# A vision tower in one launch on eight cores: normalisations split over two engines, and the end of the masked softmax in another order with fewer filler matmuls

## The chip, the cores and the metric

The kernel runs on all 8 cores of one Trainium2 chip, in one launch. Each core works on its own images with the whole network; the cores exchange nothing. The metric is the device time of the slowest core, in microseconds.

Engines are named as the profile names them: PE is the matmul engine (PEld its weight loads), DVE the VectorE, ACT the ScalarE, POOL the GpSimd, SP the engine that issues DMAs.

## What is computed

The input is 32 images of 3x96x96. A patch embedding makes 37 tokens of 256 numbers for each image. Then come four layers; each is an attention-like part and a feed-forward part, each with a normalisation ahead of it and a residual sum behind it:

```python
def _layernorm(x, axis=-1, eps=1e-05):
    m = jnp.mean(x, axis=axis, keepdims=True)
    v = jnp.var(x, axis=axis, keepdims=True)
    return (x - m) / jnp.sqrt(v + eps)
...
    h = _L0_tok_ref(x, L0_tok_W, L0_tok_b, L0_tok_cls_token, L0_tok_pos_embed)
    h = h + _L0_attn_ref(_layernorm(h, axis=-1), ...)
    h = h + _L0_ffn_ref(_layernorm(h, axis=-1), ...)
    h = h + _L1_attn_ref(_layernorm(h, axis=-1), ...)
    h = h + _L1_ffn_ref(_layernorm(h, axis=-1), ...)
    h = h + _L2_attn_ref(_layernorm(h, axis=-1), ...)
    h = h + _L2_ffn_ref(_layernorm(h, axis=-1), ...)
    h = h + _L3_attn_ref(_layernorm(h, axis=-1), ...)
    h = h + _L3_ffn_ref(_layernorm(h, axis=-1), ...)
    return h
```

Two of the parts hold a softmax attention: layer 1 (8 heads, latent keys and values) and layer 2's feed-forward part, which begins with an attention of its own (16 heads, softmax over the tokens of an image) and goes on with a mixture of experts. The latter part normalises its input a second time, and once more behind its attention. Layer 3's attention part normalises its own output, and its feed-forward part scales tokens by their root of squares. So there are ten places of normalisation in a core's program.

## The kernel before

A core holds 4 images, 148 tokens. They lie in two tiles (`TILES` = 2) of `ROWS` = 74 rows (two images each) and 256 columns: `h` is the stream, `xn` the normalised copy, and `xT` the copy turned for the matmuls (128 rows, `KD` = 2 halves, `COLS` = 148 columns). Every engine has its own program, written out by hand stage after stage; they meet by semaphores only, and each engine works strictly in the order written. Expert weights stream through a ring of four buffers that SP fills ahead.

**Normalise** (class at line 290, ten instances, names ending in `_ln`) has one program for each engine. DVE takes the statistics of both tiles (lines 318 and 321) and adds epsilon (line 323). POOL takes the power of -1/2 (line 362), for both tiles in one small instruction. DVE then subtracts the mean and multiplies by the root, a tile at a time, in one instruction with two per-row scalars (line 339). PE runs filler matmuls meanwhile (line 371, `keep_warm(11)`: products of a zero tile that nobody reads), then turns each tile with two transposes as soon as it is there (lines 375 to 379), and ACT and DVE copy one half each of the result from PSUM to `xT` (lines 392 and 356, or with factors at 388, 390, 352, 354). Two instances take a second root on POOL (line 365): the layer 2 one with `again` multiplies by it in a second pass (line 345), and the `rooted` one of layer 3 multiplies the two roots first (line 335).

**MaskedSoftmax** (class at line 877, instances `l1a_sm` with 4 items and `l2f_sm` with 8) works on items of four heads. For item i: PE makes the scores (lines 907 and 908), DVE subtracts the maximum (914, 918), ACT takes the exponential (924), PE turns the result (`tensor_turn`, 932), ACT keeps it (940), PE mixes the values with it (`tensor_mix`, 952). When the items of a tile are through, DVE divides by the sums (`vector_scale`, 958 and 960), PE turns the mixture (`tensor_turn_mix`, 967), ACT keeps that (973), PE makes the output (`tensor_output`, 983 and, where there is a bias, 986), DVE adds it to the stream (`vector_add`, 991). The items go through as a pipeline: in round i each engine does one step each for items i, i - 2, i - 3 and so on, by the offsets of line 886. After the last item's scores PE runs five more rounds, and each begins with three fillers (line 1005).

## Time and profile before

| | |
|---|---|
| median of 3 runs | 483.73 us (483.56 to 484.07) |
| the profiled execution: its own time | 484.86 us |
| its span on the slowest core (core 6), first to last instruction | 483.1 us |
| spans of cores 0 to 7 | 477.6, 481.2, 477.7, 477.3, 477.6, 479.2, 483.1, 479.5 us |
| mean granted TensorE clock of cores 0 to 7, share of full | 0.986, 0.975, 0.982, 0.980, 0.981, 0.976, 0.972, 0.976 |
| PE busy | 444.3 us, 92% of the span |
| DVE, ACT, POOL busy | 209.8, 188.4, 48.4 us |
| fillers (line 132): PE busy | 51.6 us in 368 instructions, two for each filler |
| HBM read | 47.83 MB, 99 GB/s over the span |
| granted clock in 144 to 150 us, the middle of the softmax of layer 2, core 6 | 1.00, PE busy for 5.18 of 6 us |

The span is the time from a core's first instruction to its last; the run's own time has 1.8 us more around it. Times in the rows are microseconds from the core's first instruction unless marked ns. A filler or any other full-precision matmul stands in the trace as two instructions. The granted clock has two levels, full (1.00) and half (0.50); a stretch with a value between them was partly at either.

### The profile page before, as it was taken

To read this page: it belongs to the slowest core of one execution; us is meant where nothing else is said; L and a number is where in the kernel's file an instruction comes from. 1 tells how busy PE (TensorE), PEld (TensorE's weight loads), DVE (VectorE), ACT (ScalarE), POOL (GpSimd) and SP (SyncE) were. 2 spreads that over 40 slices of the span, in tenths; PEclk is the share of its full clock that TensorE was granted. 3 is DMA by queue.
4 is the path that set the end of the run, shared out by engine and by line. 5 is a ranking of instruction groups with operands and counts; after the bars stand their busy time and mean duration, and the time that the engine had idled before them with its cause. 6 is when DMAs were issued, how large, how long until landed. Compare 5 with 4: busy or idle time off the path is not lost. (4 is left out here: it accounts for less than half of the span.)

```text
span 483.1 us, 8570 instructions; the slowest of 8 cores (477.3 to 483.1 us)
## 1 busy us (share of the span) xinstructions
PE 444.3 (92%) x3374; PEld 401.2 (83%) x3374; DVE 209.8 (43%) x524; ACT 188.4 (39%) x429; POOL 48.4 (10%) x52
## 2 busy tenths in 40 slices
PE   7897989988989999999888879799999999999995
PEld 5655858975868889999877866789999999999995
DVE  1393553546454466324149654544333333233321
ACT  3103031126244243435153202685554645545440
POOL 1081000100040031000005310200000000000000
PEclk8999999899799899999999999799999999999999
DMA  7991098065000005867850000000040413400000
GB/s 215 304 330 46 17 304 294 1 192 184 0 1 1 1 1 180 282 236 245 256 197 1 1 0 1 0 1 1 1 175 1 175 39 138 171 5 1 2 1 13
DMA packets 7231, 48.53 MB, mean 100 GB/s; under 512 B 852, under 2 KB 1384, under 8 KB 1800
## 3 DMA queue, kind: packets, MB, share of 16 engines
q1 hardware_dynamic: 6996, 47.75, 29.6%
q8 instruction: 27, 0.44, 0.4%
q10 hardware_dynamic: 196, 0.24, 0.2%
q14 instruction: 12, 0.10, 0.1%
HBM read 47.83 MB, written 0.15 MB: 99 GB/s over the span
## 5 line engine op out<-in xcount | busy, mean ns | idle before, releaser
L2393 ACT ACTIVATE l3f_hid<-ps,l3f_mean_scale 128x512 f32<-128x512 f32 x64 | 44.3, 692 | 54.2 <-PE ps L2309 54.2
L2319 PE MATMUL ps<-l3f_combT,l3f_hid 128*128 128x37 f32 x512 | 61.4, 278 | 0.0
L2319 PEld LDWEIGHTS ps<-l3f_combT,l3f_hid 128*128 128x128 f32 x512 | 59.8, 192 | 0.0
L132 PE MATMUL ps<-warm 128*128 128x128 f32 x368 | 51.6, 291 | 5.7 <-PEq L93 3.2
L132 PEld LDWEIGHTS ps<-warm 128*128 128x128 f32 x368 | 47.9, 204 | 8.2 <-issue 5.6
L2419 DVE SCALAR_TENSOR_TENSOR l3f_upT<-ps,pack_l3f,l3f_upT 128x148 fp32r<-128x148 f32 x64 | 20.8, 367 | 64.3 <-ACT l3f_upT L2384 64.3
L2285 PE MATMUL ps<-xT,ring 128*128 128x148 f32 x256 | 39.7, 300 | 0.8 <-DVE l3f_upT L2419 0.8
L2329 PE MATMUL ps<-l3f_backT,ring 128*128 128x148 f32 x256 | 38.5, 295 | 0.7 <-DVE l3f_backT L2428 0.7
L2297 PEld LDWEIGHTS ps<-l3f_ident,l3f_upT 128*111 128x111 f32 x256 | 34.9, 177 | 4.4 <-DVE l3f_upT L2419 0.6
L1607 PE MATMUL ps<-xT,ring 128*128 128x148 f32 x256 | 35.4, 299 | 0.9 <-ACT l2m_share L1680 0.9
L2384 ACT ACTIVATE l3f_upT<-ps,pack_l3f 128x296 fp32r<-128x296 f32 x64 | 29.3, 513 | 16.7 <-PE ps L2285 16.7
L2285 PEld LDWEIGHTS ps<-xT,ring 128*128 128x128 f32 x256 | 34.6, 194 | 1.0 <-DVE l3f_upT L2419 1.0
L1607 PEld LDWEIGHTS ps<-xT,ring 128*128 128x128 f32 x256 | 34.3, 198 | 1.1 <-ACT l2m_share L1680 1.1
L2329 PEld LDWEIGHTS ps<-l3f_backT,ring 128*128 128x128 f32 x256 | 33.9, 190 | 0.8 <-issue 0.7
L2297 PE MATMUL ps<-l3f_ident,l3f_upT 128*111 128x128 f32 x256 | 33.3, 252 | 0.5 <-DVE l3f_upT L2419 0.5
L1648 PE MATMUL ps<-l2m_hid,ring 128*128 128x148 f32 x256 | 33.5, 289 | 0.0
L1648 PEld LDWEIGHTS ps<-l2m_hid,ring 128*128 128x128 f32 x256 | 32.6, 190 | 0.2 <-issue 0.2
L1709 DVE TENSOR_TENSOR l2m_hid<-l2m_act_out,l2m_share 128x148 f32<-128x148 f32 x56 | 19.8, 362 | 29.5 <-ACT l2m_act_out L1686 29.2
L2309 PE MATMUL ps<-l3f_up,l3f_to_slots 111*128 111x512 f32 x64 | 31.3, 489 | 0.0
L2370 DVE CAST l3f_up<-ps 111x512 fp32r<-111x512 f32 x32 | 22.0, 686 | 18.2 <-PE ps L2297 18.1
L1686 ACT ACTIVATE l2m_act_out<-ps,pack_l2f 128x148 f32<-128x148 f32 x56 | 20.8, 384 | 16.0 <-PE ps L1607 7.3
L2428 DVE COPY l3f_backT<-ps 128x296 f32<-128x296 f32 x32 | 15.0, 467 | 23.3 <-PE ps L2319 23.3
(443 smaller groups left out, 642.0 us busy)
## 6 DMA issues: line engine op xcount, KB each, us to landing
ring<-in_experts_dram SPq DMA_DIRECT2D x36, 1024.0 KB, 8.8
pack_l2a<-in_pack_l2a_dram SPq DMA_DIRECT2D x1, 1684.0 KB, 21.3
pack_l<-in_pack_l_dram SPq DMA_DIRECT2D x1, 1662.0 KB, 16.4
pack_l3a<-in_pack_l3a_dram SPq DMA_DIRECT2D x1, 1299.0 KB, 11.9
pack_l2f<-in_pack_l2f_dram SPq DMA_DIRECT2D x1, 1072.0 KB, 23.0
pack_l3f<-in_pack_l3f_dram SPq DMA_DIRECT2D x1, 1058.0 KB, 14.1
pack_l0a<-in_pack_l0a_dram SPq DMA_DIRECT2D x1, 1025.0 KB, 10.9
ring<-in_tok_w_dram SPq DMA_DIRECT2D x2, 384.0 KB, 7.3
```

The costliest lines, as they stand in the source:

```text
L132: self.nc.tensor.matmul(self.ps[:, bank, :128], self.warm[:, :], self.warm[:, :], start=True, stop=True)
L1607: mm = self.nc.tensor.matmul(self.raised_in(c), self.w1(e)[:, k, f * 128:(f + 1) * 128], self.m.xT[:, k, :], start=(k == 0), stop=(k == KD ...
L1648: mm = nc.tensor.matmul(back.sums[:, d, :], self.w2(e)[:, f, d * 128:(d + 1) * 128], hid[:, e % 2, f, :], start=False, stop=(e == E - 1 an ...
L1686: nc.scalar.activation(act_out[:, c % 4, :], self.raised_in(c), ACT.Gelu_apprx_tanh, bias=b1[:, e, f:f + 1]).then_inc(S["gelued"], 1)
L2285: mm = nc.tensor.matmul(raised_token(e, f), w1(e)[:, k, f * 128:(f + 1) * 128], m.xT[:, k, :], start=(k == 0), stop=(k == KD - 1))
L2297: mm = nc.tensor.matmul(m.ps[:STACK, 2 + half, q * 128:(q + 1) * 128], upT[:, e % 2, half * KH + q, s, :, :].rearrange("p c t -> p (c t)") ...
L2309: nc.tensor.matmul(m.ps[:, half, :], to_slots[:STACK, e, s, :], up[:, n % 2, half * HALF:(half + 1) * HALF], start=True, stop=True).then_i ...
L2319: mm = nc.tensor.matmul(m.ps[:, 6, f * T:(f + 1) * T], hid[:, n % 2, f * 128:(f + 1) * 128], combT[:, e, s * T:(s + 1) * T], start=True, s ...
L2329: mm = nc.tensor.matmul(back.sums[:, d, :], w2(e)[:, f, d * 128:(d + 1) * 128], backT[:, e % 2, f, :], start=False, stop=(e == E - 1 and f ...
L2370: copy(up[:, n % 2, half * HALF:(half + 1) * HALF], m.ps[:STACK, 2 + half, :]).then_inc(up_kept[half], 1)
L2384: nc.scalar.activation(upT[:, e % 2, f, :, 0:PARTS:2, :], src, ACT.Identity, bias=b1[:, e, f:f + 1]).then_inc(S["high"], 1)
L2393: nc.scalar.activation(hid[:, n % 2, half * HALF:(half + 1) * HALF], m.ps[:, half, :], ACT.Gelu, scale=mean_scale[:, e, s:s + 1]).then_inc ...
```

## The change

In a normalisation, DVE now subtracts the mean from both tiles right behind the statistics (signal `shifted`), while POOL takes the root. When the root is there, DVE multiplies tile 0 by it, and ACT multiplies tile 1 (an activation with a per-row scale, ahead of ACT's copy of `xT`). PE waits for tile 0 on one signal and for tile 1 on another. Where there is a second pass, it is split the same way.

In the masked softmax, the five last rounds of PE are written out: the same steps, in nearly the same order, with one filler ahead of the last item's turning and two ahead of the last output, in place of fifteen. The output of tile 0 moves behind the last item's mixing, and in DVE's program `vector_add` of tile 0 moves behind `vector_scale` of tile 1 (`ADD` = 8). ACT's softmax program is as it was.

```diff
@@ Normalise.vector
+        for t in range(TILES):
+            vector.tensor_scalar(self.tok[:, t, :], self.src[:, t, :], self.mv[:, t, 0:1], None,
+                                 ALU.subtract).then_inc(self.shifted, 1)
         dve.wait_ge(self.inverted, 1)
         if self.rooted:
             dve.wait_ge(self.inverted2, 1)
             vector.tensor_tensor(self.rstd[:, :], self.rstd[:, :], self.rstd2[:, :], ALU.mult).then_inc(self.step, 1)
             dve.wait_ge(self.step, 4)
-        done = 0 if self.again is None else TILES
-        for t in range(TILES):
-            vector.tensor_scalar(self.tok[:, t, :], self.src[:, t, :], self.mv[:, t, 0:1], self.rstd[:, t:t + 1],
-                                 ALU.subtract, ALU.mult).then_inc(self.step if done else self.centred, 1)
+        dve.wait_ge(self.shifted, 1)
+        vector.tensor_scalar(self.tok[:, 0, :], self.tok[:, 0, :], self.rstd[:, 0:1], None, ALU.mult).then_inc(
+            self.centred[0], 1)
         if self.again is not None:
             dve.wait_ge(self.inverted2, 1)
-            for t in range(TILES):
-                dve.wait_ge(self.step, 3 + t + 1)
-                vector.tensor_scalar(self.again[:, t, :], self.tok[:, t, :], self.rstd2[:, t:t + 1], None,
-                                     ALU.mult).then_inc(self.centred, 1)
+            dve.wait_ge(self.centred[0], 1)
+            vector.tensor_scalar(self.again[:, 0, :], self.tok[:, 0, :], self.rstd2[:, 0:1], None, ALU.mult).then_inc(
+                self.centred_again[0], 1)
@@ Normalise.scalar
+        copy = self.nc.scalar.activation
+        act.wait_ge(self.shifted, TILES)
+        act.wait_ge(*((self.step, 4) if self.rooted else (self.inverted, 1)))
+        copy(self.tok[:, 1, :], self.tok[:, 1, :], ACT.Copy, scale=self.rstd[:, 1:2]).then_inc(self.centred[1], 1)
+        if self.again is not None:
+            act.wait_ge(self.inverted2, 1)
+            act.wait_ge(self.centred[1], 1)
+            copy(self.again[:, 1, :], self.tok[:, 1, :], ACT.Copy, scale=self.rstd2[:, 1:2]).then_inc(self.centred_again[1], 1)
@@ MaskedSoftmax
-    TURN, MIX, SCALE, TURN_MIX, OUTPUT, ADD = 2, 3, 3, 4, 5, 6
+    TURN, MIX, SCALE, TURN_MIX, OUTPUT, ADD = 2, 3, 3, 4, 5, 8
...
+        self.tensor_turn(pe, last - 1)
+        self.tensor_mix(pe, last - 2, values)
+        pe.wait_ge(self.shifted, self.items)
+        self.m.keep_warm(1, 0)
+        self.tensor_turn(pe, last)
+        self.tensor_mix(pe, last - 1, values)
+        if self.per_tile - 1 + self.TURN_MIX > last:
+            self.tensor_turn_mix(pe, 0)
+        self.tensor_mix(pe, last, values)
+        self.tensor_output(pe, 0, w, bias)
+        self.tensor_turn_mix(pe, 1)
+        self.m.keep_warm(2, 0)
+        self.tensor_output(pe, 1, w, bias)
```

The program of DVE in the first normalisation (`l0a_ln`) was:

```order
14 L318 BN_STATS l0a_ln_stats<-h 74x6 x2
15 L321 BN_AGGR l0a_ln_mv<-l0a_ln_stats 74x2 x2
16 L323 TENSOR_SCALAR l0a_ln_var<-l0a_ln_mv 74x2
17 L339 TENSOR_SCALAR xn<-h,l0a_ln_mv,l0a_ln_rstd 74x256 x2
18 L356 COPY xT<-ps 128x148
```

It is now as follows; each row `x2` is one instruction for each tile:

```order
14 L320 BN_STATS l0a_ln_stats<-h 74x6 x2
15 L323 BN_AGGR l0a_ln_mv<-l0a_ln_stats 74x2 x2
16 L325 TENSOR_SCALAR l0a_ln_var<-l0a_ln_mv 74x2
17 L335 TENSOR_SCALAR xn<-h,l0a_ln_mv 74x256 x2
18 L343 TENSOR_SCALAR xn<-xn,l0a_ln_rstd 74x256
19 L359 COPY xT<-ps 128x148
```

The two instructions with both scalars have become two with the mean alone, ahead of the wait for the root, and one with the root alone; tile 1's is on ACT.

The program of PE at the end of layer 2's softmax (`l2f_sm`, rows `warm` are the fillers, `l2f_sm_scores` a turning, `l2f_v` a mixing, `l2f_sm_mix` the turning of a mixture, `l2f_sm_mixT` an output) was, up to the last output:

```order
179 L132 MATMUL ps<-warm 128x128 x3
180 L932 MATMUL ps<-ident,l2f_sm_scores 74x74 x4
181 L952 MATMUL ps<-l2f_v,l2f_sm_turnedP 74x17 x4
182 L983 MATMUL ps<-pack_l2f,l2f_sm_mixT 74x256 x2
183 L132 MATMUL ps<-warm 128x128 x3
184 L932 MATMUL ps<-ident,l2f_sm_scores 74x74 x4
185 L952 MATMUL ps<-l2f_v,l2f_sm_turnedP 74x17 x4
186 L132 MATMUL ps<-warm 128x128 x3
187 L952 MATMUL ps<-l2f_v,l2f_sm_turnedP 74x17 x4
188 L132 MATMUL ps<-warm 128x128 x3
189 L967 MATMUL ps<-ident,l2f_sm_mix 128x74 x2
190 L132 MATMUL ps<-warm 128x128 x3
```

And it is now, the last output included:

```order
176 L943 MATMUL ps<-ident,l2f_sm_scores 74x74 x4
177 L963 MATMUL ps<-l2f_v,l2f_sm_turnedP 74x17 x4
178 L132 MATMUL ps<-warm 128x128
179 L943 MATMUL ps<-ident,l2f_sm_scores 74x74 x4
180 L963 MATMUL ps<-l2f_v,l2f_sm_turnedP 74x17 x8
181 L994 MATMUL ps<-pack_l2f,l2f_sm_mixT 74x256 x2
182 L978 MATMUL ps<-ident,l2f_sm_mix 128x74 x2
183 L132 MATMUL ps<-warm 128x128 x2
184 L994 MATMUL ps<-pack_l2f,l2f_sm_mixT 74x256 x2
```

Twelve of the fifteen fillers are gone, and the first output stands behind the mixing of the last two items. The end of layer 1's softmax (`l1a_sm`) differs only in that its first turning of a mixture stands between the last two mixings, before and now, so its order stays and the fillers alone go.

## Rows read from the trace of the kernel before

**Rows 1.** Windows of core 6: us, length, each engine busy (count), clock, DMA share, GB/s
```profile
84.00:87.00 3.00, 2.20 (x20) 1.94 (x21) 1.51 (x7) 0.39 (x2) 0.00 (x0) 1.00 0.00 0
87.00:90.00 3.00, 3.00 (x15) 3.00 (x14) 1.51 (x12) 0.96 (x3) 0.00 (x0) 0.53 0.00 0
156.00:159.00 3.00, 2.96 (x34) 2.77 (x32) 0.68 (x2) 0.41 (x1) 0.00 (x0) 1.00 0.00 0
```

**Rows 2.** Timeline, first normalisation: start, busy, engine, line, [idle <-releaser]
```profile
17.23 0.70 POOL L362 TENSOR_TENSOR l0a_ln_rstd<-l0a_ln_var,minus_half 74x2 f32<-74x2 f32 x1 [14.62 <-DVE l0a_ln_var L323]
17.96 0.73 DVE L339 TENSOR_SCALAR xn<-h,l0a_ln_mv,l0a_ln_rstd 74x256 f32<-74x256 f32 x2 [0.81 <-POOL l0a_ln_rstd L362]
...
19.13 0.29 ACT L392 ACTIVATE xT<-ps 128x148 f32<-128x148 f32 x1 [12.32 <-PE ps L377]
```

**Rows 3.** Line 345, one-scalar form: duration min/median/max ns
```profile
L345 DVE TENSOR_SCALAR l2f_again<-xn,l2f_ln_rstd x2: 342/346/349, 135.4 to 135.6; 74x256 f32<-74x256 f32 x2
```

**Rows 4.** Line 365, the second root on GpSimd, both times
```profile
L365 POOL TENSOR_TENSOR l2f_ln_rstd<-l2f_ln_var,minus_half x1: 835/835/835, 134.5 to 134.5; 74x2 f32<-74x2 f32 x1
L365 POOL TENSOR_TENSOR l3f_ln_rstd<-l3f_ln_var,minus_half x1: 694/694/694, 287.0 to 287.0; 74x2 f32<-74x2 f32 x1
```

**Rows 5.** Groups of ScalarE: count, busy us, mean ns, idle before
```profile
L1366 ACT ACTIVATE l2a_causal<-pack_rows 74x296 fp32r<-74x296 f32 x1 | 0.4, 432 | 0.0
...
L390 ACT ACTIVATE xT<-ps,pack_l3f 128x148 f32<-128x148 f32 x1 | 0.4, 385 | 8.2 <-PE ps L377 8.2
```

**Rows 6.** Timeline, ScalarE in the normalisation of layer 2
```profile
134.41 0.68 ACT L1542 ACTIVATE l2f_sm_turnedP<-warm 64x592 f32<-64x592 f32 x1
```

**Rows 7.** Timeline, end of the masked softmax of layer 1
```profile
72.67 0.40 ACT L940 ACTIVATE l3f_slotsT<-ps 74x296 f32<-74x296 f32 x1
72.75 0.75 PEld L132 LDWEIGHTS ps<-warm 128*128 128x128 f32 x6
...
73.42 0.36 PEld L932 LDWEIGHTS ps<-ident,l1a_sm_scores 74*74 74x74 f32 x4
...
73.98 0.41 ACT L940 ACTIVATE l3f_slotsT<-ps 74x296 f32<-74x296 f32 x1 [0.92 <-PE ps L932]
...
76.56 0.66 PEld L952 LDWEIGHTS ps<-l3f_slotsT 128*74 128x74 f32 x8
...
77.13 0.65 PEld L983 LDWEIGHTS ps<-l1a_out_w,l1a_sm_mixT 128*74 128x74 f32 x4
...
77.60 0.42 DVE L960 TENSOR_TENSOR l1a_sm_mix<-ps,l1a_sm_den 74x256 f32<-74x256 f32 x1
...
78.28 0.85 PEld L132 LDWEIGHTS ps<-warm 128*128 128x128 f32 x6
...
79.05 0.25 PEld L967 LDWEIGHTS ps<-ident,l1a_sm_mix 74*128 74x128 f32 x2
...
79.49 0.29 ACT L973 ACTIVATE l1a_sm_mixT<-ps 128x148 f32<-128x148 f32 x1 [3.05 <-PE ps L967]
79.90 0.69 PEld L983 LDWEIGHTS ps<-l1a_out_w,l1a_sm_mixT 128*74 128x74 f32 x4
```

**Rows 8.** Timeline, end of the masked softmax of layer 2
```profile
153.28 0.28 ACT L973 ACTIVATE l2f_sm_mixT<-ps 128x148 f32<-128x148 f32 x1
...
154.14 0.65 PEld L983 LDWEIGHTS ps<-pack_l2f,l2f_sm_mixT 128*74 128x74 f32 x4
...
159.49 0.69 PEld L983 LDWEIGHTS ps<-pack_l2f,l2f_sm_mixT 128*74 128x74 f32 x4
```

**Rows 9.** Line 318 on core 6, where a normalisation begins: ns, first and last start
```profile
L318 DVE BATCH_NORM_STATS2 l1fg_ln_stats<-h x2: 405/414/424, 82.0 to 82.3; 74x6 f32<-74x256 f32 x2
L318 DVE BATCH_NORM_STATS2 l2a_ln_stats<-h x2: 405/414/423, 101.9 to 102.3; 74x6 f32<-74x256 f32 x2
```

**Rows 10.** The same line on core 0
```profile
L318 DVE BATCH_NORM_STATS2 l1fg_ln_stats<-h x2: 405/414/423, 81.0 to 81.4; 74x6 f32<-74x256 f32 x2
L318 DVE BATCH_NORM_STATS2 l2a_ln_stats<-h x2: 405/414/423, 99.3 to 99.7; 74x6 f32<-74x256 f32 x2
```

More of the change, by code:

```diff
@@ L307, in __init__ @@
         self.var, self.rstd, self.var2, self.rstd2 = small("var"), small("rstd"), small("var2"), small("rstd2")
[L308 to L309 removed]
+        (self.counted, self.varred, self.inverted, self.step, self.inverted2, self.shifted, self.turned, self.kept) = (
+            m.sem(f"{name}_{n}") for n in ("counted", "varred", "inverted", "step", "inverted2", "shifted", "turned", "kept"))
+        self.centred = [m.sem(f"{name}_centred_{n}") for n in ("vector", "scalar")]
+        self.centred_again = None if again is None else [m.sem(f"{name}_centred_again_{n}") for n in ("vector", "scalar")]
     def vector(self, dve):
@@ L374, in tensor @@
         for t in range(TILES):
-            pe.wait_ge(self.centred, t + 1)
+            pe.wait_ge((self.centred if self.again is None else self.centred_again)[t], 1)
             for k in range(KD):
```

24 lines of the change are left out of this document (7 added, 17 removed).

## The prediction, made before the changed kernel was run

> **What bounds the kernel now.** I read the page first (shares, slices, critical chain), then the spans and clocks of the cores, the timelines around the two edits, the rows of single lines, and last the windows for the clock. PE is busy for 92% of the span, but in the part that the change touches (0 to 290 us) it is so because fillers stand in its waits: there the stages are chains in which PE, DVE, ACT and POOL wait for each other, and what ends a wait last is worth its time in full. PE waits for no expert weights anywhere after the first 15 us, so nothing in DMA takes a gain back: the packs and ring items land long before their use. The second half (experts of layer 3) is PE-bound and untouched.
>
> The metric is the slowest core, and the cores differ by the clock. [Rows 1] show how: in 84 to 87 us, the stretch of a normalisation, PE is busy for 2.20 of 3 us, and then 87 to 90 runs at 0.53 of the clock, near its lower level of 1.2 GHz. The price of one such fall is in [rows 9, 10]: from one normalisation to the next core 6 takes 19.9 us (82.0 to 101.9), core 0, which has no fall there, 18.3 (81.0 to 99.3). So a fall costs 1.6 us. Core 6, the slowest, has nearly every fall that any core has. In 156 to 159 us, the softmax end with its fillers, PE is busy for 2.96 us and the clock stays at 1.00 [rows 1].
>
> **The normalisations.** The root takes POOL 0.70 us from 17.23; DVE does nothing meanwhile (0.81 us idle), and then needs 0.73 us for both tiles, from 17.96 to 18.69 [rows 2]. ACT's copy follows 0.44 us later, behind the transposes. Now:
> - Centring: two one-scalar instructions. That form takes 346 ns and starts again after some 0.27 [rows 3]: 0.62 us in all, inside POOL's 0.70. Its cover is the root; it costs nothing as long as it does not slow that.
> - It may: in layer 2 the second root ran beside two such DVE instructions and took 835 ns; in layer 3, beside an idle DVE, 694 [rows 4]. The nearest row for a root beside centring is the former: +0.14 us. Bounds: 0, and the whole of the centring (+0.62) if POOL has to wait it out. Nothing makes POOL faster. I take +0.14. The skill has a rule that speaks against the change here: the Trainium skill, "Advanced Engine Details and Errata", VectorE Performance Modes, says GpSimd instructions and Vector instructions that use both ports "will interfere/block eachother". Interference gives the +0.14, blocking the rival C below.
> - DVE's share behind the root is now 0.35 us in place of 0.73, but tile 1 is ACT's. The trace has no copy of 74x256 from SBUF with a per-row scale. Below it stands the scaled copy of 148 columns, 385 ns [rows 5]; above it the plain copy of 296 columns, 432 ns, plus what a scale adds, 385 - 294 = 91 ns [rows 5, 2], or 0.52 us. I take 0.49, nearer the upper since 256 columns are, and 0.03 us from the root to its start (DVE's own is 0.03). So tile 1 is there 0.52 us behind the root against 0.76: 0.24 less, of which 0.14 is given back. 0.1 us for each place; with the bounds of ACT alone 0.07 to 0.37.
> - ACT must be free. It sat idle for 1.1 us or more before its copy in each of the ten places; in layer 1 it ends another copy just as the root comes. In layer 2's `again` it does not: ACT is in a fill of zeros from 134.41 to 135.09 [rows 6], 0.5 us past the first root, and then has two dependent scalings of 0.5 us, so tile 1 is there at 136.1 against 135.98: +0.1 us. What is queued behind it on ACT (its copy of `xT`) waits for the same transposes as before.
> Sum: nine places by -0.09 and one by +0.1: **-0.7 us** (bounds -3.1 and, with POOL held, +4).
>
> **The end of layer 1's softmax.** In [rows 7] turning takes PE 0.36 us (73.42) and ACT starts to keep its result 0.56 after its start (73.98, for 0.41). A mixing takes 0.57 (76.56 to 77.13), and DVE's scaling begins 1.04 after its start (77.60) and takes 0.42. An output with bias takes 1.15 (77.13 to 78.28). ACT keeps a turned mixture 0.44 after its turning's start (79.05, 79.49), for 0.29. Three fillers are 0.75, one 0.25. From the first removed filler, 72.75: turning of item 2 to 73.11; ACT has item 1 at 73.07, so mixing 1 goes from 73.13 to 73.70; one filler to 73.95; turning of item 3 to 74.31, kept at 74.92; mixing 2 to 74.88; the turned mixture of tile 0 (0.25) to 75.13, kept at 75.61; mixing 3 to 75.70; output 0 to 76.85. The scaling of tile 1 is done at 75.13 + 1.04 + 0.42 = 76.59, so its turning follows the output at 76.85, ACT has it at 77.58, and the last output begins at 77.64 against 79.90 [rows 7]: **-2.3 us**. The two fillers ahead of it (0.5) lie in ACT's 0.73 and cost nothing. What is late next is output 0, then DVE's scaling.
>
> **The end of layer 2's softmax.** ACT begins to keep tile 0's mixture at 153.28 [rows 8] as before, right behind item 5. Mixing 5 goes from 153.4 to 154.0, filler and turning of item 7 to 154.6 (kept at 155.18), mixing 6 to 155.15, mixing 7 from 155.23 to 155.80. Output 0 (some 0.7 us, [rows 8] at 154.14) now fills the wait for the scaling, done at 156.7; turning 156.8, ACT to 157.5, last output 157.6 against 159.49 [rows 8]: **-1.9 us**. Moving `vector_add` of tile 0 behind the scaling costs nothing: its output ends at 156.5 at the earliest, and DVE is free from 156.7 until 158.7. It also takes that add off DVE ahead of the scaling.
>
> **The sum at an unchanged clock** is -0.7 - 2.3 - 1.9 = -4.9 us: 484.86 becomes 480.0 for the profiled execution, which lies 1.1 above the median; for the median 478.8.
>
> **The clock.** Twelve of fifteen fillers, each a full 128-column product, leave an end of 5 us in which PE has turnings, mixings of 17 or 33 columns and waits of up to 0.4 us. That resembles 84 to 87 us more than 156 to 159 [rows 1]. No row shows this end without fillers: below it costs nothing, above it one fall of 1.6 us in each end. A fall there stretches output 0, the last fillers and the last output. The cores stand at different times, so some will fall and some not, and the slowest tends to be one that does. I take one fall in the two ends for the slowest core: +1.6 us, so **480.4 us**. The Trainium skill, "TensorE: Matmul & The Clock Gate", Part 4: PE-mode transpose, says that a transpose does not count as busy PE time in the way a matmul does; by that rule the turnings that are left would not hold the clock, which is on the side of a fall.
>
> **Rivals.**
> - A, the clock holds in both ends: 478.8. For it: in the middle of the softmax it holds without a filler. Against: there each round has a 296-column score, and the ends have none.
> - A2, the clock holds, and more comes back: a scaling at ACT's lower bound, or one of the earlier falls behind a normalisation goes, since PE's wait there is shorter: 1.6 less, 477.2. Against: that wait shrinks by 0.1 us only.
> - B, the slowest core falls in both ends: 478.8 + 3.2 = 482.0.
> - C, slower: POOL's root waits for the centring. Then each place loses 0.62 and wins 0.24: +0.4 by ten is +4.0, with -4.2 from the ends and +1.6 for a fall +1.4: 485.1. It decides once a root beside centring takes over 1.2 us instead of the 0.84 of [rows 4], which is what speaks against it.
> - D, the ends hide something else, as if the fillers only filled waits: 483.5. The walk above leaves PE idle for less than 1 us of each end, and before it has no idle there, so this is unlikely.
>
> **How the numbers follow.** Forecast (one fall) 0.45, own range 479.5 to 481.4; A 0.25; A2 0.08; B 0.13; C 0.05; D 0.04. The range 477.6 to 482.6 leaves out C, D and half of A2, and takes up the bounds of ACT's scaling (to -2.4 more) only in part, since its row is near. This kernel's measurement can tell 0.2%, 1.0 us, from no change: below 482.8 is faster. That is the forecast, A, A2 and nearly all of B, 0.87; same 0.07; slower 0.06.
>
> **What would show it.** Right: roots at 0.83 us with DVE busy beside them; line 335's two instructions over before the root; ACT's scaling near 0.49 us; the last output of layer 1 some 2.2 us sooner behind the first scores and layer 2's 1.9; on some cores a stretch at half clock that begins in a softmax end, on others none. Wrong: roots over 1 us; ACT's scaling late because ACT is busy; no half clock in any end (then A), or half clock in both on the slowest core (B); spans that fall by under 2 us with the clock unchanged (D).

## The result, and the profile after

The changed kernel took 475.80 us (median of 4 runs, 475.23 to 476.50) against 483.71 (483.56 to 484.07) for the kernel before: a ratio of 0.9835, interval 0.9821 to 0.9849, 7.9 us less. The forecast was 480.4, with a range down to 477.6: the sign was right, the size less than half of what came. The profiled execution took 475.23 us; its spans by core are 470.1, 469.7, 473.4, 473.4, 471.4, 468.2, 472.2 and 472.1 us, 7.8 us less than before on average.

Some chips of the experiments ran a die (four cores) at a much lower clock in many executions: ratios leave these executions out, mean spans take only dies whose cores all stay under 487 us, and of a disturbed core only the stages before the disturbance are read.

The first normalisation on core 3, timeline (start, busy, engine, line, [idle <-releaser]), answers to [rows 2]:

```profile
14.81 0.60 DVE L335 TENSOR_SCALAR xn<-h,l0a_ln_mv 74x256 f32<-74x256 f32 x2
14.98 0.73 POOL L365 TENSOR_TENSOR l0a_ln_rstd<-l0a_ln_var,minus_half 74x2 f32<-74x2 f32 x1 [12.38 <-DVE l0a_ln_var L325]
15.75 0.35 DVE L343 TENSOR_SCALAR xn<-xn,l0a_ln_rstd 74x256 f32<-74x256 f32 x1 [0.33 <-POOL l0a_ln_rstd L365]
15.81 0.51 ACT L389 ACTIVATE xn<-xn,l0a_ln_rstd 74x256 f32<-74x256 f32 x1 [8.98 <-POOL l0a_ln_rstd L365]
...
16.76 0.29 ACT L403 ACTIVATE xT<-ps 128x148 f32<-128x148 f32 x1 [0.44 <-PE ps L380]
```

The centring is over 0.30 us before the root; the root takes 0.73 us beside it in place of 0.70; ACT scales tile 1 in 0.51 us, and that tile is there 0.61 us behind the root's end, 0.76 before. (The root's line is 365 for its first root and 368 for its second now.)

The lines of the roots on core 3, durations in ns, answer to [rows 4]:

```profile
L365 POOL TENSOR_TENSOR l1fg_ln_rstd<-l1fg_ln_var,minus_half x1: 729/729/729, 77.9 to 77.9; 74x2 f32<-74x2 f32 x1
L365 POOL TENSOR_TENSOR l2f_ln_rstd<-l2f_ln_var,minus_half x1: 801/801/801, 123.8 to 123.8; 74x2 f32<-74x2 f32 x1
L368 POOL TENSOR_TENSOR l2f_ln_rstd<-l2f_ln_var,minus_half x1: 694/694/694, 124.5 to 124.5; 74x2 f32<-74x2 f32 x1
```

In eight places the first root takes 0.73 us. In l2f and l3f, where DVE has three small instructions of its own ahead of the centring, it takes 0.80 (0.69 before). The second root of l2f is down from 0.83 to 0.69, though DVE works beside it for nearly all of that time.

End of layer 1's softmax, core 3, timeline, answers to [rows 7]:

```profile
69.87 0.40 ACT L951 ACTIVATE l3f_slotsT<-ps 74x296 f32<-74x296 f32 x1
69.91 0.32 PEld L943 LDWEIGHTS ps<-ident,l1a_sm_scores 74*74 74x74 f32 x4
...
72.64 0.64 PEld L994 LDWEIGHTS ps<-l1a_out_w,l1a_sm_mixT 128*74 128x74 f32 x4
...
73.10 0.42 DVE L971 TENSOR_TENSOR l1a_sm_mix<-ps,l1a_sm_den 74x256 f32<-74x256 f32 x1
...
74.33 0.29 ACT L984 ACTIVATE l1a_sm_mixT<-ps 128x148 f32<-128x148 f32 x1 [1.74 <-PE ps L978]
74.67 0.64 PEld L994 LDWEIGHTS ps<-l1a_out_w,l1a_sm_mixT 128*74 128x74 f32 x4
```

From ACT's keeping of item 1 to the last output: 4.80 us, 7.23 before. End of layer 2's softmax, the same core, answers to [rows 8]:

```profile
143.51 0.28 ACT L984 ACTIVATE l2f_sm_mixT<-ps 128x148 f32<-128x148 f32 x1
...
146.17 0.38 PEld L994 LDWEIGHTS ps<-pack_l2f,l2f_sm_mixT 128*74 128x74 f32 x2
...
146.72 0.25 PEld L994 LDWEIGHTS ps<-pack_l2f,l2f_sm_mixT 128*74 128x74 f32 x1 [0.18 <-issue]
...
148.98 0.76 PEld L994 LDWEIGHTS ps<-pack_l2f,l2f_sm_mixT 128*74 128x74 f32 x4
```

And windows over it (columns as [rows 1]):

```profile
142.00:145.00 3.00, 2.51 (x33) 2.31 (x33) 0.79 (x2) 1.38 (x6) 0.00 (x0) 1.00 0.00 0
145.50:146.00 0.50, 0.50 (x7) 0.50 (x7) 0.00 (x0) 0.00 (x0) 0.00 (x0) 0.72 0.11 33
145.00:148.00 3.00, 2.98 (x19) 2.16 (x18) 0.67 (x2) 0.39 (x1) 0.00 (x0) 0.62 0.02 5
```

The clock falls to its lower level, 1.2 GHz, at 145.7, in the last mixings and 0.5 us ahead of output 0. Within output 0 weight loads then come 0.43 us apart, with 0.18 of "issue" between them. Output 0 starts 2.66 us behind ACT's keeping (the walk has 2.52), the last output 5.47 instead of 4.32. This fall is on all eight cores, and on six it lasts 6.8 us in place of 3.4.

Where the statistics of a normalisation start, on core 3, answers to [rows 9, 10]:

```profile
L320 DVE BATCH_NORM_STATS2 l1fg_ln_stats<-h x2: 405/414/423, 76.7 to 77.0; 74x6 f32<-74x256 f32 x2
L320 DVE BATCH_NORM_STATS2 l2a_ln_stats<-h x2: 405/414/423, 94.9 to 95.2; 74x6 f32<-74x256 f32 x2
L320 DVE BATCH_NORM_STATS2 l2f_ln_stats<-h x2: 406/416/425, 122.6 to 122.9; 74x6 f32<-74x256 f32 x2
```

With these starts for every core, the program falls into stages, and the lowest and mean over the eight cores tell the edit from the clock (us; the stage runs from the named statistics to the next):

| from | lowest before, after | mean before, after |
|---|---|---|
| start | 13.4, 13.1 | 14.3, 13.7 |
| l0a | 25.1, 24.9 | 25.5, 25.5 |
| l0fg | 17.0, 16.9 | 17.9, 17.1 |
| l1a (softmax of layer 1) | 22.2, 19.6 | 22.2, 19.6 |
| l1fg | 18.3, 18.2 | 19.5, 18.2 |
| l2a (state space) | 27.8, 27.7 | 30.3, 28.1 |
| l2f (softmax of layer 2) | 28.5, 28.1 | 28.5, 28.9 |
| l2g | 77.5, 77.4 | 79.0, 78.2 |
| l3a, l3o, l3f to the end | 241.2, 241.1 | 242.0, 241.9 |

The edits show in the lowest values, except in l2f, where every core has the fall: 0.1 us in each normalisation, 2.6 with the end of layer 1. The rest, in the means of l0fg, l1fg, l2a, l2f and l2g, is clock: a fall costs 1.7 us behind l0fg, l1fg or l2g, 2.8 in the state space. Behind l0fg four cores fell before and one now; behind l1fg six and none; in the state space seven and one; behind l2g seven and two.

### The profile page after: what moved, and what is told of

Same layout as the page of the kernel before. It is cut to its first block and busy times, and to the rows that moved or that the text cites. A ratio compares the mean times of both kernels' runs of the same rounds, so it can differ in the third digit from the quotient of the medians.

```text
span 473.4 us, 8515 instructions; the slowest of 8 cores (468.2 to 473.4 us)
## 1 busy us (share of the span) xinstructions
PE 435.7 (92%) x3326; PEld 391.8 (83%) x3326; DVE 210.5 (44%) x533; ACT 193.5 (41%) x440; POOL 48.5 (10%) x52
## 5 line engine op out<-in xcount | busy, mean ns | idle before, releaser
L132 PE MATMUL ps<-warm 128*128 128x128 f32 x320 | 44.3, 290 | 5.8 <-PEq L93 3.3
L132 PEld LDWEIGHTS ps<-warm 128*128 128x128 f32 x320 | 41.3, 203 | 8.1 <-issue 5.7
L2400 ACT ACTIVATE l3f_upT<-ps,pack_l3f 128x296 fp32r<-128x296 f32 x64 | 29.2, 513 | 16.7 <-PE ps L2301 16.7
L1725 DVE TENSOR_TENSOR l2m_hid<-l2m_act_out,l2m_share 128x148 f32<-128x148 f32 x56 | 19.8, 362 | 30.0 <-ACT l2m_act_out L1702 29.7
L2386 DVE CAST l3f_up<-ps 111x512 fp32r<-111x512 f32 x32 | 21.9, 686 | 18.2 <-PE ps L2313 18.1
## 6 DMA issues: line engine op xcount, KB each, us to landing
pack_l3f<-in_pack_l3f_dram SPq DMA_DIRECT2D x1, 1058.0 KB, 13.4
```

The lines of the kernel that those rows point to most:

```text
L132: self.nc.tensor.matmul(self.ps[:, bank, :128], self.warm[:, :], self.warm[:, :], start=True, stop=True)
L2386: copy(up[:, n % 2, half * HALF:(half + 1) * HALF], m.ps[:STACK, 2 + half, :]).then_inc(up_kept[half], 1)
L2400: nc.scalar.activation(upT[:, e % 2, f, :, 0:PARTS:2, :], src, ACT.Identity, bias=b1[:, e, f:f + 1]).then_inc(S["high"], 1)
```

## The experiments

Ratios are to the kernel before on the same chip. The last column is the mean span of a core, over all executions, beside that of the kernel before (us); a ratio of "none" had too few executions for one. The kernel before has 478.3 to 479.4 in its five groups, so a difference of 1 us between two chips says nothing.

| label | what it is | ratio, 95% | mean span, before |
|---|---|---|---|
| e1_norms | new normalisations alone | 0.9867, 0.9841 to 0.9894 | 474.0, 479.2 |
| e2_ends | new softmax ends alone | 0.9840, 0.9807 to 0.9873 | 473.3, 479.2 |
| e3_fill13 | before, 13 fillers in normalisations | 0.9848, 0.9823 to 0.9873 | 474.5, 479.2 |
| e4_refilled | the change, 15 fillers in the ends | 0.9851, 0.983 to 0.9873 | 473.7, 479.2 |
| e5_both13 | the change, 13 fillers in normalisations | 0.9847, 0.9746 to 0.9949 | 473.7, 479.4 |
| e6_ends13 | e2_ends, 13 fillers in normalisations | none | 474.5, 479.4 |
| e7_fill9 | before, 9 fillers in normalisations | 1.0038, 1.0007 to 1.0069 | 482.3, 479.4 |
| e8_end4 | before, 20 fillers in the ends | none | 478.4, 479.4 |
| e9_best9 | e5_both13 but l2a and l3a, 9 in layer 2's end | 0.9838, 0.9822 to 0.9854 | 471.8, 478.5 |
| e10_best6 | the same with 6 | 0.9871, 0.9855 to 0.9887 | 471.6, 478.5 |
| e11_norms9 | e1_norms, 9 fillers in normalisations | 1.0023, 1.001 to 1.0036 | 480.3, 478.5 |
| e12_after | the change once more | 0.9824, 0.9792 to 0.9855 | 470.8, 478.5 |
| e13_wait9 | before, one wait of the state space filled | none | 475.7, 479.2 |
| e14_waits | the change, two more waits filled | none | 470.5, 479.2 |
| e15_waits9 | e9_best9 and e14_waits together | 0.9798, 0.973 to 0.9866 | 470.1, 479.2 |
| e16_dve_both | the change, DVE scales both tiles | 0.9870, 0.9807 to 0.9932 | 473.7, 479.2 |
| e17_all | e15_waits9, fillers in two more places | 0.9790, 0.9765 to 0.9814 | 470.4, 478.3 |
| e18_again | e15_waits9 once more | none | 469.4, 478.3 |

And this is what their traces show: on how many of eight cores a stretch at half clock begins in four places. Each row is one execution. Two kernels were traced twice (after and e12_after; e15_waits9 and e18_again), and their counts differ by up to two cores in these places, and by four behind l0fg (six, then two), so a difference of one or two cores shows nothing.

| kernel | normalisations, fillers | fillers in the ends | behind l1fg | state space | end of layer 2's softmax | behind l2g |
|---|---|---|---|---|---|---|
| before | old, 11 | 15 | 6 | 7 | 0 | 7 |
| e7_fill9 | old, 9 | 15 | 8 | 5 | 0 | 1 |
| e3_fill13 | old, 13 | 15 | 0 | 2 | 0 | 0 |
| e8_end4 | old, 11 | 20 | 1 | 7 | 0 | 1 |
| e13_wait9 | old, 11 | 15 | 5 | 0 | 0 | 1 |
| e2_ends | old, 11 | 3 | 1 | 5 | 8 | 2 |
| e6_ends13 | old, 13 | 3 | 0 | 5 | 8 | 0 |
| e1_norms | new, 11 | 15 | 0 | 0 | 0 | 7 |
| e4_refilled | new, 11 | 15 | 0 | 0 | 0 | 7 |
| e11_norms9 | new, 9 | 15 | 6 | 5 | 0 | 1 |
| after | new, 11 | 3 | 0 | 1 | 8 | 2 |
| e12_after | new, 11 | 3 | 0 | 3 | 8 | 0 |
| e5_both13 | new, 13 | 3 | 0 | 1 | 8 | 0 |
| e9_best9 | new, 13 | 9 in layer 2 | 0 | 3 | 3 | 0 |
| e10_best6 | new, 13 | 6 in layer 2 | 0 | 3 | 6 | 0 |
| e14_waits | new, 11 | 3 | 0 | 0 | 7 | 1 |
| e16_dve_both | new, 11 | 3 | 0 | 7 | 7 | 1 |
| e15_waits9 | new, 13 | 9 in layer 2 | 0 | 0 | 1 of 6 | 0 |
| e18_again | new, 13 | 9 in layer 2 | 0 | 0 | 2 of 6 | 0 |
| e17_all | new, 13 | 9 in layer 2 | 0 | 0 | 6 | 0 |

In e9_best9, e10_best6, e15_waits9, e17_all and e18_again "13" leaves out l2a and l3a, which keep 11. In e7_fill9, e11_norms9, e14_waits and e16_dve_both four cores each also fell 5 us behind the statistics of l2f, where the changed kernel has no fall.

### Which half of the change moves the clock

**e1_norms** is the changed kernel with the `MaskedSoftmax` of before, **e2_ends** the kernel before with the new one, **e4_refilled** the changed kernel with its twelve fillers back. The expectations call W the theory that PE's wait in a normalisation brings the half clock behind it, P the theory that the place in time does, and F that the missing fillers bring the fall in layer 2's end.

```diff
+        pe.wait_ge(self.shifted, self.items)
+        self.m.keep_warm(3, 0)
         self.tensor_turn(pe, last - 1)
         self.tensor_mix(pe, last - 2, values)
-        pe.wait_ge(self.shifted, self.items)
-        self.m.keep_warm(1, 0)
+        self.m.keep_warm(3, 0)
         self.tensor_turn(pe, last)
+        self.m.keep_warm(3, 0)
         self.tensor_mix(pe, last - 1, values)
...
+        self.m.keep_warm(3, 0)
         self.tensor_mix(pe, last, values)
...
-        self.m.keep_warm(2, 0)
+        self.m.keep_warm(3, 0)
         self.tensor_output(pe, 1, w, bias)
```

e1_norms:

> The new normalisations alone, with the softmax end of before. Each normalisation is shorter by 0.1 to 0.2 us in the trace of the whole change, so about -1.3 us without the clock. Theory W (the stretches at half clock behind normalisations go because PE waits less in each): they go here too. From one normalisation to the next, l1fg to l2a takes 18.2 us on nearly all cores (20.0 on seven of eight before) and l2a to l2f 27.7 (30.6 before): 483.7 - 1.3 - 1.7 - 2.9, about 478. Theory P (they go because the shorter softmax end of layer 1 shifts what follows, or because it has fewer fillers): 20.0 and 30.6 stay on most cores, and the time is about 482.4.

e2_ends:

> The new softmax ends alone, with the normalisations of before. Without the clock the two ends give 2.4 + 1.9 = 4.3 us. Theory W: the half clock behind the normalisations stays (20.0 and 30.6 us on most cores), and one more comes in the end of layer 2's softmax, where it lay in all cores of the changed kernel: from l2f to l2g 28 to 29 us in place of 26.6. About 483.7 - 4.3 + 1.6 to 2.6 = 481 to 482. Theory P: l1fg to l2a 18.2, l2a to l2f 27.7 as in the changed kernel, so about 475.8 + 1.3 = 477.

e4_refilled:

> The whole change, but with all fifteen fillers back in both ends, three at each of five places, in the new order. So it has the new normalisations and the new order alone. Price of the twelve fillers by the working of the prediction: 3 us in each end, less what lies in ACT's and DVE's waits, about 2.0 us in each. Theory F (the half clock in the end of layer 2's softmax comes because its fillers are gone): l2f to l2g shows none, 28.4 us on all cores, where the changed kernel has 28.1 to 29.2; l1a to l1fg is 21.7 to 22.2 in place of 19.6. Sum 475.8 + 2.3 + 2.0 - 2.6 = 477.5. Rival (the fall comes wherever this end is short of scores, fillers or not): it stays, and the time is about 480.

e1_norms went as theory W said behind l1fg and in the state space (18.2 and 27.7 us on all cores). But e2_ends, at 0.984, was far faster than W allowed: it lost the fall behind l1fg on all cores but one (19.7, then 18.3 us) with the old normalisations and less PE work ahead of them. That speaks for P. Either half alone gives 6 to 8 us, and both together 8: they remove in part the same falls. In part only, since e1_norms keeps seven behind l2g and e2_ends five in the state space. e4_refilled has the new order with all fillers, and its stages are those of e1_norms (22.1 and 28.6 us to 22.1 and 28.7): with the fillers in place the order gives 0.1 us at most. The old order without the fillers was not run, so how much of the ends' gain the fillers would give without the new order is not shown. And with 15 fillers layer 2's end holds its clock on all cores, with 3 on none: theory F held, though behind l2g seven cores fell again, and the time was 0.985.

### How many fillers a wait needs

```diff
# e3_fill13 (kernel before), e5_both13 (the change), e6_ends13 (e2_ends)
-            self.m.keep_warm(11)
+            self.m.keep_warm(13)
# e7_fill9 (kernel before), e11_norms9 (e1_norms)
-            self.m.keep_warm(11)
+            self.m.keep_warm(9)
# e8_end4 (kernel before), ahead of each last round
-                self.m.keep_warm(3, 0)
+                self.m.keep_warm(4, 0)
```

e3_fill13:

> The kernel before with 13 fillers for 11 in every normalisation that runs them. PE's weight loads are idle for 0.67 us there before the first transpose, and a filler takes 0.24, so the two lie in the wait and cost nothing. Theory W (a stretch at half clock follows because PE waits in the normalisation): with 0.5 us less of waiting at least as many of them go as with the change: l1fg to l2a 18.3, l2a to l2f 27.8 on most cores, the one behind l2g too; 476 to 479. Theory P, or that the transposes and not the wait are what counts: the falls stay, 483.7, or up to 484.5 if the fillers delay the first transpose.

e7_fill9:

> The kernel before with 9 fillers for 11 in every normalisation, so that PE waits for 1.15 us in place of 0.67 ahead of the first transpose. No work on the path changes. Theory W: the half clock comes behind more normalisations and on more cores (l0a, l1a, l3a among them), stages of 1.7 us more; 1.00 to 1.02 of before. Rival (the position of the stage in the program decides, not the wait): same as before, 0.998 to 1.002.

e11_norms9:

> The new normalisations with the old softmax end, as e1_norms, but with 9 fillers for 11 in the normalisations: PE's wait there is 1.1 us in place of 0.64, nothing on the path changes. Theory W: the falls that e1_norms lost come back, l1fg to l2a 20 us on most cores and l2a to l2f 30 on some; 3 us or more over e1_norms' 0.987. Rival (it is the split itself, DVE and ACT sharing the scaling, that holds the clock): 18.2 and 27.7 stay, and the time is e1_norms'.

e8_end4:

> The kernel before with four fillers for three in each of the five last rounds of both softmaxes: 20 half-fillers' pairs in all, five fillers of 0.25 us in each end, so each end is up to 1.25 us longer, and PE is busier than before everywhere. Theory P (a fall comes or not by where the normalisation lies in time, and 1.25 us of shift is enough to move it, as the 2.5 us of e2_ends were, where seven of eight cores lost the fall from l1fg to l2a though their PE worked less): l1fg to l2a goes to 18.3 us on most cores, and the time is 0.997 to 1.002 of before in spite of 2.2 us of added work. Theory W alone (only the wait in the normalisation counts): 20.0 us on most cores stays, and the time is 1.004 to 1.006.

Two more fillers in each normalisation, with not a step of the work changed, gave the old kernel 1.5%, nearly the whole of the change's gain. They cost nothing but in l2a and l3a, where the stage is 0.3 us longer. Windows over the normalisation l1fg: core 5 of e7_fill9, then core 4 of e3_fill13.

```profile
79.00:82.00 3.00, 1.68 (x16) 1.22 (x15) 1.34 (x6) 0.29 (x1) 0.69 (x1) 1.00 0.00 0
82.00:85.00 3.00, 3.00 (x17) 3.00 (x17) 1.85 (x14) 0.57 (x2) 0.00 (x0) 0.52 0.00 0
```

```profile
81.00:84.00 3.00, 2.57 (x25) 2.12 (x24) 1.06 (x5) 0.29 (x1) 0.69 (x1) 1.00 0.04 14
84.00:87.00 3.00, 3.00 (x25) 3.00 (x25) 2.03 (x15) 1.06 (x3) 0.00 (x0) 1.00 0.00 0
```

PE is busy for 1.68 of 3 us, then the clock reads 0.52; or for 2.57, and it stays. With 9 fillers all eight cores fall behind l1fg, with 13 none. With 9 there are also new falls that the kernel before lacks, behind l3o on seven cores (9.4 us to l3f in place of 7.7), and falls begin nearer: 3.7 to 4.1 us behind the statistics of l1fg on four cores, where the earliest with 11 fillers, in any kernel, begins at 4.2. In e11_norms9 two fillers fewer turned e1_norms' 0.987 into 1.002: the falls came back in spite of the split.

e8_end4 makes PE busier, its end of layer 1 1.1 us longer and that of layer 2 0.9, and leaves the normalisations alone, yet one core falls behind l1fg where six did, and one behind l2g where seven did. The state space kept its seven. The mean span agrees: 1.0 us under the kernel before in spite of 2.0 us of added work. So the wait alone does not decide. e2_ends took work away and e8_end4 added some, and both lost the fall behind l1fg; what they share is that the stage stands elsewhere in time. That is an argument for position; no run shifts a stage and leaves everything else alone. With 13 fillers no kernel fell behind l1fg or l2g. With 9, eight and six cores fell behind l1fg, but only one behind l2g, where seven had with 11. So 9 are too few behind l1fg and not in every place.

e5_both13:

> The whole change with 13 fillers for 11 in the normalisations. Theory W (PE's wait in a normalisation brings the half clock behind it, and fillers inside that wait hold it off at no cost): behind the normalisation l2g no core falls, 77.4 us from l2g to l3a; the fall in the end of layer 2's softmax stays, as its fillers are still missing. Against the changed kernel -1 us, some 0.985 - 0.002 = 0.981 to 0.983 of the kernel before. Rival (the normalisations' falls had gone already, so nothing is left to win, and two fillers delay the first transposes by 0.3 us in some places): 0.984 to 0.986.

e6_ends13:

> The new softmax ends with the old normalisations and 13 fillers in them. Beside e5_both13 it differs by the normalisations alone, with the clock held in both. Theory: the split over two engines is worth 0.14 us in each of nine places, 1.2 us, and no more; so this is 1.2 us over e5_both13, 0.984 to 0.986 of before, and the l1fg to l2a stage is 18.3 us on all cores, l2a to l2f 28.1. Rival (the split is what removes the falls): 20.0 and 30.6 on several cores, over 0.990.

e5_both13 had no fall behind l2g, as said. Its time, 0.9847, is the rival's, but the interval takes in both. The changed kernel had lost most of these falls already, and the two fillers cost 0.4 us in l2a and in l3a. e6_ends13 has one undisturbed execution (478.39 us); its stages are 0.1 us above e5_both13's, and five of its cores fell in the state space.

### The wait in the state space

The fall there was the largest, and neither half of the change touches the stage. The kernel before on core 6, timeline, then windows:

```profile
116.48 0.83 PE L132 MATMUL ps<-warm 128*128 128x128 f32 x6
...
116.80 1.28 ACT L1390 ACT_TABLE_LOAD   x1
...
119.12 1.07 PE L1325 MATMUL ps<-ident,l2a_xc 128*74 128x128 f32 x8 [1.81 <-ACT l2a_xc L1393]
```

```profile
117.00:119.00 2.00, 0.31 (x3) 0.12 (x2) 0.27 (x1) 1.99 (x6) 0.00 (x0) 1.00 0.00 0
119.00:121.00 2.00, 1.54 (x15) 1.31 (x16) 0.59 (x1) 1.76 (x5) 0.00 (x0) 1.00 0.00 0
121.00:124.00 3.00, 3.00 (x29) 3.00 (x27) 2.16 (x4) 0.35 (x1) 0.00 (x0) 0.55 0.00 0
```

PE waits 1.81 us for ACT, which loads a table (1.28 us) and then makes `l2a_xc`, and the half clock follows. **e13_wait9** fills that wait in the kernel before; **e14_waits** does so in the changed kernel, with six more in a wait of layer 3:

```diff
-                m.keep_warm(3, LOGS_BANK)
+                m.keep_warm(9, LOGS_BANK)
                 pe.wait_ge(S["x_ready"], KI)
# e14_waits, besides
                 def turn_dispatch(e):
+                    if e == 2:
+                        m.keep_warm(6, 2)
                     pe.wait_ge(D_["low"], e + 1)
```

e13_wait9:

> The kernel before with nine fillers for three in one wait of layer 2's state space, where PE stands idle for 1.81 us ahead of the turning of l2a_xc, right ahead of the stretch at half clock that seven of eight cores had there (from 19 us behind the normalisation l2a). Six fillers are 1.5 us and lie inside the wait. Theory W, widened (a wait of PE brings the half clock that follows, in whatever stage): no core falls there, l2a to l2f 27.8 us on all eight in place of 30.6 on seven, everything else as before: 483.7 - 2.8, 0.994 of before. Rival (the fall there is tied to the position or to the normalisations, since e1_norms, which doesn't touch this stage, lost it on all cores): 30.6 stays on most cores, 0.998 to 1.002.

e14_waits:

> The changed kernel with the same six fillers in the state space, and six more ahead of layer 3's third expert (2.05 us of PE idle), behind which a stretch at half clock began 20 us after the normalisation l3f on most cores. Theory W: l2a to l2f 27.7 us on all cores, behind l3f 195.7 to 195.9 us on all; the fall in the end of layer 2's softmax stays. 2 to 3 us under the changed kernel, 0.977 to 0.980 of before. Rival (position): as the changed kernel, 0.982 to 0.985.

e13_wait9 on core 6, the same places:

```profile
115.92 2.17 PE L132 MATMUL ps<-warm 128*128 128x128 f32 x18
...
118.56 1.07 PE L1325 MATMUL ps<-ident,l2a_xc 128*74 128x128 f32 x8 [0.47 <-ACT l2a_xc L1393]
```

```profile
120.00:123.00 3.00, 3.00 (x39) 2.93 (x40) 2.68 (x5) 0.79 (x2) 0.00 (x0) 1.00 0.00 0
```

No core falls there, 27.8 us on all eight, 30.6 on seven before, and the mean span is 3.5 us less. Behind l2g one core fell where seven did, though nothing is changed there but the 2.8 us by which the stage begins sooner. In e14_waits no core falls there either (27.7 on all). The six fillers in layer 3 are not shown to give anything: from l3f to the end e14_waits takes 195.7 or 195.8 us on its six undisturbed cores, where the changed kernel's profile had 196.6 to 198.4, but e12_after, without them, has 195.7 to 195.8 on all eight. Against it, four cores of e14_waits fell 5 us behind l2f. The best times were 479.33 us for e13_wait9 and 474.70 for e14_waits.

### Fillers back in layer 2's end, and more waits filled

**e9_best9** and **e10_best6** put back some of the fillers, for layer 2 alone (`deep`), three or two at each place:

```diff
-        self.m.keep_warm(1, 0)
+        self.m.keep_warm(3 if deep else 1, 0)
         self.tensor_turn(pe, last)
         self.tensor_mix(pe, last - 1, values)
+        self.m.keep_warm(3 if deep else 0, 0)
...
-        self.m.keep_warm(2, 0)
+        self.m.keep_warm(3 if deep else 2, 0)
```

> The whole change, with nine fillers in the end of layer 2's softmax (three, three and three; the changed kernel has three, the kernel before fifteen) and 13 in every normalisation except l2a and l3a, where two more delayed the next stage by 0.3 us. Theory F (the missing fillers bring the half clock of the end of layer 2's softmax, and six are enough against it): no core falls from l2f to l2g, 26.6 + 1.5 = 28.1 us, and none behind l2g, 77.4: together 105.5 us, where the changed kernel has 106.6 to 107.9. About 0.980 of before, 1 to 2 us under e12_after. Rival (six are too few): the fall stays, l2f to l2g takes 30 us or more, and the time is 1 us over e12_after.

> As e9_best9 with two, two and two fillers in the end of layer 2's softmax. Theory F with a low need: no fall, 27.4 us from l2f to l2g, 0.7 us under e9_best9. Rival: the fall of half clock is there on most cores, 28.8 us or more, and the time is that of e12_after or 0.7 us over it.

> The changed kernel once more, beside these three on their chip: 0.9835 of before, and a fall in the end of layer 2's softmax on every core, none behind l1fg, whatever the chip.

Without a fall the stage l2f takes 27.2 us with six fillers, 27.7 with nine, 28.6 with fifteen: 0.16 us for each. So an estimate for the change's three is 26.7, 1.9 us under fifteen; no trace has three fillers without a fall. By that estimate a fall in it costs 1.4 us (28.1) or 2.5 (29.2). e12_after came out as expected: the fall in layer 2's end on every core, none behind l1fg. Three cores still fell with nine, six with six; neither was under e12_after, 0.9824.

**e15_waits9** joins e9_best9 and e14_waits, **e17_all** adds five fillers ahead of the input's arrival and three at the second place of the diff, and **e18_again** is e15_waits9 once more:

```diff
-                m.keep_warm(13)
+                m.keep_warm(18)
                 for i in range(2):
                     pe.wait_ge(loaded[i], 32)
...
-        m.keep_warm(2)
+        m.keep_warm(5)
```

> e14_waits with the fillers of e9_best9 as well: 13 in the normalisations but l2a and l3a, nine in the end of layer 2's softmax. In e9_best9 the three cores that fell there at 22.5 us behind l2f were among those with other falls ahead or a wait of PE in the softmax; the other five had 27.7 us from l2f to l2g. Theory W: with the state space's fall gone, most cores have 27.7 and 77.4; 1.5 us under e14_waits on the slowest core, 0.974 to 0.978. Rival (position): three or more cores still fall at 22.5, 30.9 us, and it is no faster than e14_waits.

> e15_waits9 with two more waits filled: three fillers more inside the normalisation l0fg, where PE has other work in place of the eleven fillers and then waits 0.99 us, and five more at the start, ahead of the input's arrival (1.5 to 2.6 us of wait). Theory W: no core falls 5 us behind l0fg (five to seven of eight did in e15_waits9), l0fg to l1a 16.9 us on all, 1.7 us less for those; at the start fewer stretches at half clock from 8 us on, up to 1.2 us less. 0.972 to 0.977 of before. Rival (these falls come by position, and a busier start only shifts the others): the slowest core as in e18_again, within 0.5 us.

> The kernel of e15_waits9 once more, beside e17_all, since half of its runs were disturbed there. 0.978 to 0.981 of before, so 1 to 2 us under the changed kernel; l2a to l2f 27.7 us and l3f to the end 195.7 to 195.9 on all cores, at most two cores with a fall in the end of layer 2's softmax. Rival (its 0.9798 was chance): 0.982 to 0.985, as the changed kernel.

The expectation of e17_all has its three fillers in l0fg. They are not there: the line that it changes runs beside the normalisation l1a. PE still waits 0.99 us in l0fg, without a filler, and the stage from l1a on is 0.2 us longer (19.8). So that experiment doesn't test a filled wait in l0fg. Six cores fell 5 us behind l0fg in e15_waits9 and two in e17_all (at 3.2 and 4.0 us), but e18_again, the kernel of e15_waits9 without any of the new fillers, has two as well.

On undisturbed cores e15_waits9, e17_all and e18_again have no fall in the state space, none behind l2g, and two 33 us behind l3f in all. In layer 2's end, with the same nine fillers, one of six cores fell in e15_waits9, two of six in e18_again and six of eight in e17_all (30.9 us in place of 27.7). The 0.979 of e17_all has an interval that overlaps e12_after's, and its undisturbed runs took 473.2 to 474.3 us where five of six of e12_after took 474.1 to 474.9. So this is at best a few tenths of a per cent; no version shown here clearly beats the changed kernel. e18_again has one undisturbed execution, 473.46 us.

### ScalarE's part

**e16_dve_both** keeps the centring, and DVE scales both tiles except where there is a second pass:

```diff
+        if self.again is None:
+            dve.wait_ge(self.shifted, 2)
+            vector.tensor_scalar(self.tok[:, 1, :], self.tok[:, 1, :], self.rstd[:, 1:2], None, ALU.mult).then_inc(
+                self.centred[1], 1)
```

> The change without ScalarE's part: DVE centres both tiles beside the root and then scales both, except in the normalisation with the second pass. Behind the root DVE needs 0.60 us for two one-scalar instructions (as line 335 shows for the two centrings), ScalarE's tile in the changed kernel was there 0.60 us behind the root's end (0.09 to its start and 0.51). Theory: the centring is the whole gain of 0.14 us in each place and ScalarE's scaling gives nothing: each stage within 0.03 us of the changed kernel, ratio 0.982 to 0.985. Rival (the split gives what the prediction said, 0.24 us less): stages 0.1 us longer each, and with PE's wait longer again some falls come back, over 0.987.

Core 0, normalisation l1fg, timeline:

```profile
79.10 0.35 DVE L343 TENSOR_SCALAR xn<-xn,l1fg_ln_rstd 74x256 f32<-74x256 f32 x1 [0.33 <-POOL l1fg_ln_rstd L369]
79.37 0.34 DVE L347 TENSOR_SCALAR xn<-xn,l1fg_ln_rstd 74x256 f32<-74x256 f32 x1
...
80.15 0.29 ACT L407 ACTIVATE xT<-ps 128x148 f32<-128x148 f32 x1 [5.12 <-PE ps L384]
```

From the statistics' start (77.10) to the copy of `xT` it is 3.05 us; with ScalarE's scaling 3.02 (core 3: 13.74 to 16.76), before the change 3.15 (core 6: 15.98 to 19.13, [rows 2]). So the centring gives 0.10 us and ScalarE 0.03 on this path. The stages that end at the statistics of l2a and l3a were 0.3 to 0.4 us longer: DVE begins those statistics in l2a 0.38 us behind the fillers' start, where it was 0.03; why was not tried. Seven cores fell in the state space again, and the time was 0.987. The theory's 0.982 to 0.985 lies inside the interval, but its stages within 0.03 us did not come in these two places. Its mean span is 5.5 us under the kernel before, e12_after's 7.7.

## Why the prediction was right and wrong

- **Root beside centring**: taken at +0.14 us, it was +0.03 (0.73 to 0.70) in eight places and +0.11 (0.80 to 0.69) in l2f and l3f. The row behind the +0.14 was misread: the second root of l2f ran beside the two-scalar instructions of line 339, not beside one-scalar ones, and with the change it takes 0.69 us with DVE busy beside it for nearly all of that. The Trainium skill, "Advanced Engine Details and Errata", VectorE Performance Modes, says that GpSimd instructions and Vector instructions that use both ports interfere or block each other; here there was 0.03 to 0.11 us of it at most and no blocking, and no run shows whether the centring (0.34 us for a tile) uses both ports. Rival C is out.
- **ScalarE's tile**: 0.51 us against 0.49, but there 0.61 us behind the root, not 0.52, since it starts 0.10 behind it and not 0.03. The two misses nearly cancel: 0.07 to 0.14 us for each place by the stages' lowest values, 0.09 forecast. That they did is luck. The place with the second pass loses 0.2 where 0.1 was forecast (3.91 us to 4.13 from the statistics to the copies), for the reason given: ACT is in its fill of zeros until 125.10, 0.45 us past the first root.
- **End of layer 1**: -2.4 us against -2.3; every time of the walk is within 0.3 us. **End of layer 2**: -1.9 without the clock by the estimate above, as forecast. With all fillers in place the new order is worth 0.1 us at most. Rival D is out: layer 1's end has its 2.4 us.
- **The sum at an unchanged clock**, -4.9, was thus near: these terms are -1.0 (nine places) + 0.2 - 2.4 - 1.9 = -5.1, the last one the estimate.
- **The clock is the step that failed**, twice. It said one more fall, +1.6 us, in the two ends. Layer 1's end had none on any core, and layer 2's had one on every core, for 1.4 or 2.5 us: its gain was paid back about in full. The +1.6 is thus near what the new fall cost; what is missing is all that came back. The Trainium skill, "TensorE: Matmul & The Clock Gate", Part 4: PE-mode transpose, by which turnings don't count as busy time in the way a matmul does, pointed to this. Layer 1's end has turnings too and held, so the trace agrees in one end of two, and no run here tells the turnings from the narrow mixings. And the step took all earlier falls as fixed. Behind l0fg, l1fg and l2g and in the state space the average core got back 0.6, 1.3, 0.7 and 2.1 us beyond the edits. Rival A2 named such a return, of one fall, and got 0.08: "that wait shrinks by 0.1 us only". The count of fillers shows that the kernel sat on the edge: two fillers more or fewer decided for all or nearly all cores behind l1fg, and a longer end of layer 1 for five of six; [rows 9, 10] said as much, since two cores with the same program differed there.
- Of -7.8 us in the mean of the cores, the edits are -5.1 and the start -0.6, of which a part is the input's arrival; the other 2.1 are about what the lost falls gave over what the new one took.
- **What stays open**: the fall in the state space needs the wait of 1.81 us (no fall in the five kernels that fill it, e13_wait9, e14_waits, e15_waits9, e17_all and e18_again), but why it comes on no core in e1_norms, three in e12_after and seven in e16_dve_both with that wait unchanged is only argued, by position in time. Why layer 1's end holds its clock with three fillers and layer 2's does not, no run shows either.

## What to carry to other kernels

Where a stage's cores differ by a fall of the clock, look at the wait of PE ahead of it first: a filler that ends inside that wait costs nothing, and here two more in each normalisation gave nearly what the whole rewrite gave. Price fillers that stand in no wait at their full time (0.16 to 0.25 us each). Where PE has only narrow products, the clock may fall once they go: it did in layer 2's end and not in layer 1's. Look up in the trace that an added filler stands in the wait that it is meant for. A forecast for such a kernel should carry every existing fall as a term of its own, which may go as well as come, and an ablation should be read by stages and cores, since two edits that each remove the same falls don't add. One trace is one draw: the same kernel fell behind l0fg on six cores in one execution and on two in another, so counts of cores need several executions behind them.

## What the hardware showed that was not expected

A third value of the granted clock, 0.81, between the two levels, in stages where PE is busy without a break. The changed kernel, core 0, windows; then the same place of e12_after:

```profile
219.00:223.00 4.00, 4.00 (x29) 4.00 (x28) 0.00 (x0) 0.00 (x0) 0.00 (x0) 0.81 0.68 180
```

```profile
219.00:223.00 4.00, 4.00 (x34) 4.00 (x33) 1.17 (x4) 1.16 (x3) 0.00 (x0) 1.00 1.01 375
```

It reads 0.81 or 0.82 in each single microsecond of 219 to 223, so a value between the levels is not always a stretch partly at either, as was said ahead of the prediction. It cost that core 0.9 us from l2g to l3a (78.3, 77.4 in e12_after). All eight cores of the changed kernel's profiled execution have such stretches between 286 and 304 us too, for 6.5 to 15.2 us, and no core of e12_after has one. So the change by itself does not bring them, and the changed kernel's profile is a little slow for it: 196.6 to 198.4 us from l3f to the end, 195.7 to 195.8 in e12_after. And a fall can follow a wait at a distance: the one in the state space begins some 2 us after PE has gone back to work.
